# First attention of a fused block: the null score's write, the copies of the mixed values, and the place of the weight steps

### What is the reference?

```python
k = jnp.concatenate([nk, k], axis=1)          # a null key and value ahead of the others
v = jnp.concatenate([nv, v], axis=1)
sim = jnp.einsum('bhid,bjd->bhij', q, k)
bias = jnp.concatenate([null_col, attn_bias], axis=-1)
sim = sim + bias
sim = jnp.where(causal_mask, neg, sim)
sim = jnp.where(mask_p[:, None, None, :], sim, neg)
attn = jax.nn.softmax(sim, axis=-1)
out = jnp.einsum('bhij,bjd->bhid', attn, v)
...
def qgroup(w):                                 # of w_q, w_k, w_v, w_o, in groups of 128
    scales = jnp.clip(wmax - wmin, 1e-05, None) / QMAX
    base = jnp.clip(jnp.round(-wmin / scales), 0.0, QMAX)
    wq = (jnp.clip(jnp.round(w2 / scales) + base, 0.0, QMAX) - base) * scales
```

### Which lines change?

Three edits, all in the first attention. The null score goes into its column by a `tensor_reduce` with maximum over an axis of one element, in place of a `tensor_copy`; the 4 values per partition are the same. The mixed values of all batches of a row half now have their own columns of bank 6, so that two units (0 and 1, or 2 and 3) leave it in one ACT copy of 512 columns in place of two of 256; only in the last pair do units 2 and 3 leave alone, and TensorE waits for a copy once in two units. The weight steps take their places two slots, that is one unit, later: the first stands ahead of `add` of unit 1 of pair 0, and the last in unit 2 of pair 4 (it was in unit 1).

```diff
+        def alone(hp, u):
+            return hp == PAIRS_A - 1 and u >= 2
+        def mixes_copied(hp, u):
+            return hp * 2 + (u - 1 if alone(hp, u) else u // 2)
...
             def mix_copy(hp, u):
                 i, bh, W = unit(u)
+                if not bh and not alone(hp, u):
+                    return
                 act.wait_ge(s_pv, hp * 4 + u + 1)
-                dst = oT[:, hp, :].rearrange("p (b i c) -> p b i c", b=B, i=2)[:, 2 * bh:2 * bh + 2, i, :]
-                act.activation(dst, ps[:, 6, 0:2 * P].rearrange("p (b c) -> p b c", b=2), ACT.Identity,
+                n = 1 if alone(hp, u) else 2
+                first = 2 * bh if alone(hp, u) else 0
+                dst = oT[:, hp, :].rearrange("p (b i c) -> p b i c", b=B, i=2)[:, first:first + 2 * n, i, :]
+                act.activation(dst, ps[:, 6, first * P:(first + 2 * n) * P].rearrange("p (b c) -> p b c", c=P), ACT.Identity,
                                bias=vn_c[:, 0:1]).then_inc(s_oev, 1)
...
-                dve.tensor_copy(px[u][:, :, W].rearrange("p (h b) -> p b h", b=2), null_scores(hp, i, bh))
+                dve.tensor_reduce(px[u][:, :, W].rearrange("p (h b) -> p b h", b=2), null_scores(hp, i, bh).unsqueeze(3), AX.X, ALU.max)
...
                 for u in range(4):
                     after(turned_copy, hp, u, 3)
-                    weight_step(hp * 8 + 2 * u)
+                    weight_step(hp * 8 + 2 * u - 2)
                     add(hp, u)
                     after(invert, hp, u, 1)
                     rowmax(hp, u)
                     if u == 0 and hp == 0:
                         values()
-                    weight_step(hp * 8 + 2 * u + 1)
+                    weight_step(hp * 8 + 2 * u - 1)
...
-                if kind > 2:
+                if not 0 <= kind <= 2:
                     return
...
             def mix(hp, u):
-                if not (hp * 4 + u == 0):
-                    pe.wait_ge(s_oev, hp * 4 + u)
+                if mixes_copied(hp, u) and (not bh or alone(hp, u)):
+                    pe.wait_ge(s_oev, mixes_copied(hp, u))
...
+                            at = 2 * bh + b2
-                            ins = pe.matmul(ps[hd * DH:(hd + 1) * DH, 6, b2 * P:(b2 + 1) * P], v_sb[:, t, :],
+                            ins = pe.matmul(ps[hd * DH:(hd + 1) * DH, 6, at * P:(at + 1) * P], v_sb[:, t, :],
```

More of the change, by code:

```diff
@@ L1356, in early_output @@
                     if hp == pairs[0]:
-                        pe.wait_ge(s_oev, pairs[-1] * 4 + (3 if pairs[-1] == PAIRS_A - 1 else 4))
+                        pe.wait_ge(s_oev, pairs[-1] * 2 + 2)
                     ins = pe.matmul(ps[:, 7, t * P:(t + 1) * P], oT[:, hp, t * P:(t + 1) * P], wo_sb[:, hp, :],
@@ L1405, in _ @@
             ins.then_inc(ev("wkv_turned"), 1)
-            pe.wait_ge(s_oev, PAIRS_A * 4)
+            pe.wait_ge(s_oev, PAIRS_A * 2 + 1)
             for h in range(HB):
```

### Where does the old version spend its time?

One profiled execution on the slowest core, in us unless ns is written; L12 is line 12 of the kernel. 1 busy time (PEld: TensorE's weight loads), 2 busy tenths in 40 slices (PEclk: granted clock), 3 DMA queues, 4 the chain that ended last, 5 costly groups with the idle time before them and its releaser, 6 DMA issues.

```text
span 436.4 us, 7607 instructions
## 1 busy us (share of the span) xinstructions
PE 363.3 (83%) x2626; PEld 289.9 (66%) x2626; DVE 327.5 (75%) x827; ACT 235.6 (54%) x737; POOL 170.9 (39%) x137
## 2 busy tenths in 40 slices
PE   1977888878998896375969859988988999999996
PEld 1654655645667784154858748877777878888885
DVE  4588799868775357799697877368959989986564
ACT  1266677759886335543664705475536524536431
POOL 4145455555444142546685568242350040130000
PEclk9989899989999998888898969999989999999999
DMA  5710111001100020000000001304102100000001
GB/s 153 233 33 22 34 31 44 21 26 42 33 25 2 2 84 0 2 2 0 0 0 2 2 0 43 86 2 123 47 0 86 43 2 0 2 2 3 0 10 39
DMA packets 20869, 13.93 MB, mean 32 GB/s; under 512 B 2392, under 2 KB 19936, under 8 KB 20832
## 3 DMA queue, kind: packets, MB, share of 16 engines
q1 hardware_dynamic: 16016, 10.25, 8.0%
q10 hardware_dynamic: 4816, 3.21, 2.5%
HBM read 12.92 MB, written 0.52 MB: 31 GB/s over the span
## 4 chain that ended last, share of the span: by engine, by line
PE 55%; DVE 26%; issue 6%; ACT 6%; POOL 5%; DMA 1%; DVEq 0%; ACTq 0%; POOLq 0%
PE ps L1308 4%; PE ps L1325 4%; PE ps L1630 4%; DVE px L826 4%; PE ps L1622 4%; PE ps L1502 4%; PE ps L1468 3%; POOL px L377 3%; PE ps L1508 3%; PE ps L1597 3%; PE ps L1601 3%; PE ps L1272 2%; PE ps L1598 2%; PE ps L1602 2%; PE ps L1290 2%
## 5 line engine op out<-in xcount | busy, mean ns | idle before, releaser
L377 POOL TENSOR_TENSOR px<-px,rec 128x1024 f32<-128x1024 f32 (+1 forms) x32 | 52.0, 1626 | 66.6 <-DVE rec L839 66.6
L719 ACT ACTIVATE oT<-ps,weight_stat 128x512 f32<-128x512 f32 x56 | 38.3, 686 | 50.8 <-PE ps L1598 50.6
L492 ACT ACTIVATE px<-px,negm 128x129 f32<-128x129 f32 (+1 forms) x128 | 56.6, 449 | 14.0 <-DVE negm L834 13.7
L1196 DVE SCALAR_TENSOR_TENSOR oT<-ps,weight_stat,oT 128x512 f32<-128x512 f32 x56 | 41.7, 748 | 22.1 <-ACT oT L719 18.4
L408 POOL TENSOR_TENSOR px<-px,rec 128x1024 f32<-128x1024 f32 (+1 forms) x16 | 30.4, 1902 | 36.6 <-DVE rec L1027 36.6
L1325 PE MATMUL ps<-pt,v_sb 128*64 128x128 f32 x384 | 29.9, 293 | 15.4 <-DVE pt L847 9.5
L1325 PEld LDWEIGHTS ps<-pt,v_sb 128*64 128x64 f32 x384 | 22.3, 144 | 27.3 <-DVE pt L847 17.5
L826 DVE CUSTOM_DVE_ANT_0 px<-ps,bias 128x128 f32<-128x128 f32 (+1 forms) x128 | 37.8, 349 | 0.0
L847 DVE COPY pt<-ps 128x512 f32<-128x512 f32 x32 | 22.0, 689 | 18.4 <-PE ps L1308 17.8
L1308 PE MATMUL ps<-identf,px 128*128 128x128 f32 x192 | 28.5, 286 | 4.9 <-POOL px L377 4.9
L1308 PEld LDWEIGHTS ps<-identf,px 128*128 128x128 f32 x192 | 21.8, 144 | 13.8 <-issue 9.8
(11 more groups left out here) (237 smaller groups left out, 968.3 us busy)
## 6 DMA issues: line engine op xcount, KB each, us to landing
wraw<-in_L_ffn_w SPq DMA_DIRECT2D x12, 192.0 KB, 2.6
bias<-in_fside_16xSxS ACTq DMA_DIRECT2D x7, 256.0 KB, 2.6
bias<-in_fside_16xSxS ACTq DMA_DIRECT2D x7, 128.0 KB, 2.1
k_rot<-in_L_ffn_w SPq DMA_DIRECT2D x2, 448.0 KB, 3.3
kv_sb<-in_L_ffn_w SPq DMA_DIRECT2D x2, 448.0 KB, 3.4
kv_sb<-in_L_ffn_w SPq DMA_DIRECT2D x4, 192.0 KB, 2.6
x_sb<-in_x SPq DMA_DIRECT2D x2, 256.0 KB, 2.8
wq_full<-in_L_cond_Wq SPq DMA_DIRECT2D x1, 512.0 KB, 4.6
```

The lines of the kernel that those rows point to most:

```text
L377: pool.tensor_tensor(px[u][:, :, 0:W], px[u][:, :, 0:W], rec[u][:].unsqueeze(2).to_broadcast([P, 4, W]), ALU.mult).then_inc(s_norm, 1)
L492: ins = act.activation(px[u][:, k, 0:W + 1], px[u][:, k, 0:W + 1], ACT.Exp, bias=negm[u][:, k:k + 1], scale=-1.0, accum_out=sums[u][:, k:k ...
L719: act.activation(gate[n % NBUF], ps[:, 2 * (n % 2), :], ACT.Silu, scale=st[n // (2 * FG) % 2][:, 2, s:s + 1]).then_inc(ev("gate_ready"), 1)
L1196: dve.scalar_tensor_tensor(out=up[n % NBUF], in0=ps[:, 2 * (n % 2) + 1, :], scalar=st[n // (2 * FG) % 2][:, 2, FG + s:FG + s + 1], in1=gat ...
```

### What were the times without the change?

| | |
|---|---|
| median of three runs | 439.0 us (437.44 to 439.53) |
| the profiled execution's own time, and its span | 438.11 us, 436.4 us |
| busy over the span | PE 363.3 us (83%), DVE 327.5 (75%), ACT 235.6 (54%), POOL 170.9 (39%) |
| chain that ended last, by engine | PE 55%, DVE 26%, issue 6%, ACT 6%, POOL 5% |
| L826 DVE px<-ps,bias x128 (bias added) | 37.8 us, mean 349 ns |
| L377 POOL px<-px,rec x32 (probabilities scaled) | 52.0 us, mean 1,626 ns; 66.6 us idle before them, for DVE rec L839 |
| L821 DVE px<-snull x32 (null score copied) | shortest 158 ns, median 173, longest 1,658 |
| stretch 26 to 44 us: DVE, PE, ACT, POOL busy | 15.18, 13.23, 12.22, 10.66 of 18 us |
| stretch 92 to 108 us: the same | 11.15, 14.58, 12.44, 8.01 of 16 us |

### What did the forecast say?

The first attention was taken as bound by a loop through the engines, with DVE in it at every pair. Terms -2.0 - 1.1 - 3.0 + 0.6 = -5.5 us gave 433.5 us, range 430.0 to 437.3.

### Did it help?

New time over old: 0.9927, so faster.

The kernel takes 435.21 us (median of 19 runs, 433.25 to 437.20) where the kernel before took 438.39 us beside it (19 runs, 437.31 to 441.41). The ratio is 0.9927, with an interval of 0.9912 to 0.9943: 3.2 us or 0.73% faster. The profiled executions span 436.4 us before and 432.4 us after; the one after is 1.1 us under its median, so the two traces differ by a little more than the medians do.

The account below looks back on a forecast made before the run.

Parts of the forecast that it names:

- the null score: Null copy in the first attention's loop: five long copies on the chain, 0.4 us off each, 2.0 us off.
- the start: Start of the first attention: first weight step, 1.22 us, stood ahead of the first add; that start comes 1.1 us earlier.
- the weight steps: Pairs 1 and 4, between adds of units 0 and 1: 1.5 of 2.7 us gained in each, 3.0 us off.
- wider mix copies: ACT's copy at unit 3, ending a TensorE wait each pair, grows 0.47 to 0.60 us: 0.6 us on.
- The reason named for no gain at all: Shifted wide steps delay DVE's turned-bank copies, stretch POOL's products, about 3 us back; 439.5 us; within 0.5%: 0.14.

### Why was the prediction right in direction and too large in size?

The forecast was 5.5 us faster, made of 2.0 for the null score, 1.1 for the start, 3.0 for the weight steps in pairs 1 and 4, and 0.6 given back by wider mix copies. Measured were 3.2 us (ratio 0.9927, 0.9912 to 0.9943). Two terms failed: the start was worth 0.2 us, and the weight steps 1.8 in place of 3.0, of which 0.9 was TensorE's clock.

A period here is the time from the start of the second query product of one pair of heads to that of the next, in one trace of each kernel; an undisturbed pair is one that no wide weight step and no fall of the clock lengthens.

**The main cause of the gain** is DVE's stretch between the adds of units 0 and 1, which every pair of the loop waits for. Two things left it: the time in which the null score's copy stood still behind GpSimd (with the one-element maximum alone the kernel was 2.7 us faster, ratio 0.9938), and the wide weight steps (with the weight steps moved alone 2.0 us faster, 0.9954). Both together gave 3.9 us (0.9910); the merged mix copies cost some of it. With both, six periods are 5.1 us shorter. An estimate from the periods splits these: 2.1 us for the null score's write (0.42 in each of five pairs), 0.9 for the weight steps (0.69 in each of two pairs, less 0.44 in a third), and 2.1 for TensorE's clock, which in the kernel before ran at half behind the longest of these waits.

**The null score, forecast 2.0 us, as five long copies of 0.4 us each on the chain.** Right in mechanism, and its price per pair was right: an undisturbed pair went from 13.87 to 13.45 us, as the copy's 0.58 us on the chain became 0.16. All 15 copies that took over 0.5 us ended within 0.03 us of the end of an operation of POOL (GpSimd), and none of the 32 reductions lasted over 163 ns, though 15 of them ran while POOL was at work. The Trainium skill, "SBUF — State Buffer", section "Who interferes with whom", says that DVE and GpSimd share a port pair as an exclusive lock, which a copy can want and a reduction on trn2 never does. The trace agrees: 1.37 us for a copy of four elements behind a product of 1.89, and at most 0.163 for every reduction. The count was a little low, as the chain held six such copies. Beyond the 0.4 us, pair 4 became 0.95 us shorter with the null write alone, where TensorE's half clock was gone. The eight turns of probabilities after POOL's product in pair 4, in the kernel before and then with the null write alone:

```profile
91.40 1.98 PE ps L1308 x8
```

```profile
92.75 1.11 PE ps L1308 x8
```

**The weight steps, forecast 1.5 us in each of pairs 1 and 4.** The path was right and its price too high. Moved on top of the null write, the steps took 1.56 us from pair 1 (17.28 to 15.72) and 0.69 from pair 4 (16.41 to 15.72). The two differ by TensorE's clock: with the null write alone the eight turns behind POOL's product still took 1.98 us in pair 1 and 1.11 in pair 4, and these 0.87 us are the whole difference. So the moved steps are worth 0.69 us in each of the two pairs by themselves; that pair 1 comes near the forecast 1.5 is luck, for the forecast had nothing of a clock in this term. Moving them also gave back 0.44 us in pair 3 (14.60 to 15.04), a term that the forecast had not listed: the stretch between the adds of units 0 and 1 held one reduction of 1.21 us there, and now holds a rounding step of 0.68 and a reduction of 1.21. These two, on the chain of the full change:

```profile
65.90 0.68 DVE wraw L929
...
67.11 1.21 DVE q_stat L907
```

The gain was capped by what the forecast had named, DVE's copy of the turned bank, and more tightly. In pair 4 of the full change DVE goes through the second and third wide steps before it comes to that copy (its timeline):

```profile
85.69 2.32 DVE L927 SCALAR_TENSOR_TENSOR wraw<-wraw,q_stat 128x1024 f32<-128x1024 f32 x1
...
89.02 1.22 DVE L929 SCALAR_TENSOR_TENSOR wraw<-wraw,q_stat 128x1024 f32<-128x1024 f32 x1
90.16 0.68 DVE L859 COPY pt<-ps 128x512 f32<-128x512 f32 x1
```

and POOL's product in the same pair:

```profile
84.01 2.91 POOL L385 TENSOR_TENSOR px<-px,rec 128x1024 f32<-128x1024 f32 x1 [1.12 <-DVE rec L851]
```

Moved to where POOL is at work, the second wide step ended 1.09 us after POOL was through at 86.92 us; it took 2.32 us, and before it had lasted 1.47. The kernel before fits the same reading, with less to wait for: POOL's product there ended at 85.26 us, and the step 1.08 us later.

```profile
83.19 2.07 POOL L377 TENSOR_TENSOR px<-px,rec 128x512 f32<-128x512 f32 x1 [2.62 <-DVE rec L839]
```

```profile
84.87 1.47 DVE L915 SCALAR_TENSOR_TENSOR wraw<-wraw,q_stat 128x1024 f32<-128x1024 f32 x1
```

**The start, forecast 1.1 us, failed as a step.** It took the first weight step's 1.22 us as the price of the add behind it. But the scores of unit 0 came late: after the change DVE stood idle for 0.96 us and began 1.13 us after their first matmul, before it had begun 1.40 us after it, so the step had held that add for 0.27 us. And then DVE needs TensorE's values product, which it waited for until 21.98 us after the change; before, the copy of the values began at 22.15 us without a wait. One wide reduction stands behind it ahead of the add of unit 1, as before. From the first scores to POOL's first product it was 6.69 us (19.10 to 25.79) before and 6.47 (18.94 to 25.41) after: 0.2 us, not 1.1.

**The merged mix copies, forecast 0.6 us back.** The right sign, mis-sized by the row it was taken from. A plain copy of 512 columns had taken 0.60 us; this one, with a bias and a split destination, takes 0.68 to 0.70, 0.22 over the narrow one, and not 0.13. An undisturbed pair pays 0.19 us (13.64 us against 13.45 with the copies left apart). The fifteen copies that went were off the chain: ACT is not what the loop waits for, except for the one copy behind the query copy, and that is the one that grew. Alone this edit made the kernel 4.4 us slower (1.0099), more than its width explains (about 1.5 us); the trace shows a longer stretch at half clock in pairs 4 and 5 beside it, whose cause stays open.

**The reason named for no gain at all** (DVE's copies of turned banks held back, products stretched) was there in part, but not by all that the adds gained: pairs 1 and 4 still ended 2.0 and 2.1 us shorter.

Put together over six periods (92.0 us in the kernel before): the null write takes 3.3 us off, the moved weight steps 1.8 more, the merged copies give 1.0 back. That is 4.1 us in single traces, and 3.2 in the medians of 19 runs. TensorE's clock differs from one execution to the next (a mean of 0.948 to 0.963 over 17 of the kernel before), so the split is an estimate.

### What carries over to other kernels?

Look for tiny DVE instructions with a long tail (median 173 ns, longest 1,658) and lay their ends beside GpSimd's: a copy of four elements can cost as much as GpSimd's whole operation, and another opcode with the same result may not wait at all. Before counting a removed or moved piece, ask what its successor waits for next: the first weight step was worth 0.2 us of its 1.22, since TensorE's results came no earlier. Merging two copies on an engine with idle time pays nothing if the one that remains is the one that somebody waits for; there its length counts, in every turn of the loop.

### What did the runs show of the hardware that was not expected?

TensorE's clock carried part of the gain. In the kernel before it fell to half (1.2 of 2.4 GHz) in pairs 1 and 4 (and near 31 us, as after the change too). In pair 4 it fell after TensorE had been idle for much of the wait for DVE's weight steps and POOL's product. Stretches of pair 4 before, TensorE's busy time first and the granted clock after POOL's:

```profile
87.00:89.00 2.00, 0.97 (x2) 0.14 (x2) 2.00 (x11) 0.51 (x2) 0.57 (x1) 1.00 0.00 0
89.00:91.00 2.00, 0.75 (x8) 0.57 (x8) 2.00 (x3) 1.57 (x8) 2.00 (x1) 0.86 0.41 135
91.00:93.00 2.00, 1.82 (x11) 1.57 (x8) 1.40 (x11) 0.00 (x0) 0.97 (x2) 0.50 0.00 0
```

and of the kernel after:

```profile
87.00:89.00 2.00, 1.73 (x18) 1.37 (x18) 2.00 (x12) 0.90 (x2) 0.00 (x0) 1.00 0.00 0
89.00:91.00 2.00, 0.06 (x2) 0.09 (x3) 2.00 (x5) 2.00 (x9) 1.92 (x1) 1.00 0.00 0
91.00:93.00 2.00, 2.00 (x19) 1.30 (x20) 1.01 (x10) 0.29 (x2) 2.00 (x3) 1.00 0.03 8
```

After the change the idle time is broken up by a block of mixes and scores, and the clock stays at 1.00. That this is the reason is not shown: with the null score's write alone pair 4 keeps the old order of work, TensorE was as idle in the same wait, and there too the clock stayed at 1.00, while in pair 1 of that trace it fell.

```profile
89.00:91.00 2.00, 0.80 (x2) 0.00 (x0) 2.00 (x8) 1.16 (x5) 1.22 (x1) 1.00 0.09 9
91.00:93.00 2.00, 0.91 (x10) 0.67 (x11) 1.71 (x12) 0.92 (x4) 2.00 (x2) 1.00 0.41 126
```

So a wait in which TensorE idles can be paid twice, once as the wait and once as slower matmuls behind it; with the merged copies alone that second part was 2.7 us in one fall (0.89 + 0.95 + 0.84 for a mix, two query products and a turn). Executions of one program show the clock's price as well: of the kernel before, six with a mean clock of 0.952 took 440.4 to 442.7 us, and three with 0.963 took 439.9 to 440.0. With the weight steps moved alone all twelve had 0.959 or more, while 14 of 17 of the kernel before had 0.957 or less, so a part of those 2.0 us is the clock too.

Single edits did not add up: the three alone make -2.7, -2.0 and +4.4 us, and together -3.2. The long fall of the clock with the merged copies alone (2.7 us in its trace), which the full change does not have, may be most of that; no run separates it.
